# First microseconds of a fused transformer kernel: text projection of batch 0 ahead of the turns, its rest inside the unit loop, and 28 turns of the identity while x is loaded

## What was changed

TensorE turns the identity onto itself 28 times into a bank of PSUM that nobody reads, as soon as the identity is there, and then projects the text of batch 0 only (64 of 256 columns) before the first turns of x. The other 192 columns and the two text rows with Wcw and Wcb are computed in the unit loop (TensorE in the units 13 to 22, copied by VectorE five units later); before, ScalarE did these copies. The turns of batch 0 go by two PSUM banks in place of one, and the normalising, the largest value and the turns of tiles 4 to 7 are put in another order. A sigmoid of two values stands at the start of ScalarE's program, w and b are loaded second, and GpSimd's memset of v_diag stands before the roots. The waits for all of the text (TEXT_DONE) replace those for KC + 2.

```diff
@@ -166,6 +166,7 @@
     RAMP = 12
+    WARM = 28
@@ -179,6 +180,16 @@
     FP0_BANK = (1, 2) * KC
+    TURN0_BANK = (0, 7)
+    NORMALISED_AFTER = ((4, 5), (6,), (7,), ())
+    TURNED_AFTER = ((), (4, 5), (6,), (7,))
+    TEXT_REST = (13, 14, 16, 17)
+    TEXT_ROWS = (18, 20, 21, 22)
+    TEXT_LAG = 5
+    TEXT_DONE = 2 * KC + 2
+
+    def rest_bank(m):
+        return psum[:, 5 + m // 2, m % 2 * (NU - TXT):(m % 2 + 1) * (NU - TXT)]
@@ -333,6 +344,20 @@
 
+        def text_rest(n):
+            for m in (1, 3):
+                if n == TEXT_REST[m] + TEXT_LAG:
+                    V.wait_ge(text_mm, KC + m + 1)
+                    V.wait_ge(early_loaded, NEARLY)
+                    for c in (m - 1, m):
+                        ins = ve.tensor_scalar(TP[:, c, TXT:NU], rest_bank(c), small[:, 1, c:c + 1], None, ALU.add)
+                    ins.then_inc(text_copied, 2)
+            if n == TEXT_ROWS[-1] + TEXT_LAG:
+                V.wait_ge(text_mm, 2 * KC + 2)
+                for r, row in enumerate((cw_row, cb_row)):
+                    ins = ve.tensor_copy(row[:, :], psum[:, 7, r * NU:(r + 1) * NU])
+                ins.then_inc(text_copied, 2)
+
@@ -363,14 +388,18 @@
 
-        for q in range(2):
-            for i in range(q * TPK, (q + 1) * TPK):
-                moments(0, i)
-            aggregate(0, q * TPK, (q + 1) * TPK)
-            for i in range(q * TPK, (q + 1) * TPK - q):
-                normalise(0, i)
-                if i <= TPK:
-                    largest(0, i)
+        for i in range(TPK):
+            moments(0, i)
+        aggregate(0, 0, TPK)
+        for i in range(TPK):
+            if i == TPK - 1:
+                largest(0, 0)
+            normalise(0, i)
+        for i in range(1, TPK):
+            largest(0, i)
+        for i in range(TPK, TPB):
+            moments(0, i)
+        aggregate(0, TPK, TPB)
@@ -379,10 +408,9 @@
                 ramp_add(u, k, k + 1)
-            if k == 0:
-                normalise(0, TPB - 1)
-            else:
-                largest(0, TPK + k)
+            for i in NORMALISED_AFTER[k]:
+                normalise(0, i)
+            largest(0, TPK + k)
@@ -417,6 +445,8 @@
             V.wait_ge(unit_mm, n - 2 - RAMP)
+            if n == TXT:
+                V.wait_ge(text_copied, 2 * KC)
@@ -462,7 +493,8 @@
             A.wait_ge(xnT_filled, i + 1)
-            ac.activation(xnT[:, :, i * P:(i + 1) * P], psum[:, 0, :].rearrange("p (k t) -> p k t", k=KC),
+            ac.activation(xnT[:, :, i * P:(i + 1) * P],
+                          psum[:, TURN0_BANK[i % 2], :].rearrange("p (k t) -> p k t", k=KC),
@@ -471,30 +503,30 @@
 
-        for i in range(TPK):
-            turned(i)
+        A.wait_ge(ident_done, 1)
+        ac.activation(sig[:, :], half_neg[:, 0:2], ACT.Sigmoid)
         A.wait_ge(early_loaded, NEARLY)
         for m in range(KC):
             A.wait_ge(text_mm, m + 1)
-            ac.activation(TP[:, m, :], psum[:, 3 + m, 0:NU], ACT.Identity, bias=small[:, 1, m:m + 1]).then_inc(text_copied, 1)
+            ac.activation(TP[:, m, 0:TXT], psum[:, 3 + m, 0:TXT], ACT.Identity,
+                          bias=small[:, 1, m:m + 1]).then_inc(text_copied, 1)
+        for i in range(TPK):
+            turned(i)
+        for k in range(KC):
+            projected(k)
+            for i in TURNED_AFTER[k]:
+                turned(i)
+            for u in range(SLOTS):
+                ramp_tanh_of(u, k, k + 1)
         A.wait_ge(const_loaded, NCONST)
         ac.activation(sig[:, :], clips[:, :], ACT.Sigmoid).then_inc(gates_done, 1)
         ac.activation(tg[:, :], gates[:, :], ACT.Tanh).then_inc(gates_done, 1)
-        for k in range(KC):
-            projected(k)
-            turned(TPK + k)
-            for u in range(SLOTS):
-                ramp_tanh_of(u, k, k + 1)
         for j in range(KC):
             projected(KC + j)
             for u in range(SLOTS + 2 * j, SLOTS + 2 * j + 2):
                 ramp_tanh_of(u, 0, KC)
         for u in range(SLOTS + 2 * KC, 2 * RAMP):
             ramp_tanh_of(u, 0, KC)
-            if u == 2 * RAMP - 4:
-                for r, row in enumerate((cw_row, cb_row)):
-                    A.wait_ge(text_mm, KC + r + 1)
-                    ac.activation(row[:, :], psum[:, 7, r * NU:(r + 1) * NU], ACT.Copy).then_inc(text_copied, 1)
@@ -516,21 +548,40 @@
     def tensor_A():
-        def text_rows():
-            T.wait_ge(const_loaded, NCONST)
-            for r in range(2):
-                for k in range(KC):
-                    mm = te.matmul(psum[:, 7, r * NU:(r + 1) * NU], small[:, 2 + r, k:k + 1].broadcast_to([P, P]),
-                                   ctx_sb[:, k, :], start=(k == 0), stop=(k == KC - 1))
-                mm.then_inc(text_mm, 1)
+        def text_first(m):
+            T.wait_ge(text_loaded, 32)
+            for k in range(KC):
+                mm = te.matmul(psum[:, 3 + m, 0:TXT], Ws_sb[:, k, m * P:(m + 1) * P], ctx_sb[:, k, 0:TXT],
+                               start=(k == 0), stop=(k == KC - 1))
+            mm.then_inc(text_mm, 1)
+
+        def text_rest(n):
+            for m, at in enumerate(TEXT_REST):
+                if n == at:
+                    T.wait_ge(text_copied, KC)
+                    for k in range(KC):
+                        mm = te.matmul(rest_bank(m), Ws_sb[:, k, m * P:(m + 1) * P], ctx_sb[:, k, TXT:NU],
+                                       start=(k == 0), stop=(k == KC - 1))
+                    mm.then_inc(text_mm, 1)
+            for j, at in enumerate(TEXT_ROWS):
+                r, part = divmod(j, 2)
+                if n == at:
+                    T.wait_ge(const_loaded, NCONST)
+                    T.wait_ge(xnT_copied, TPB)
+                    for k in (2 * part, 2 * part + 1):
+                        mm = te.matmul(psum[:, 7, r * NU:(r + 1) * NU], small[:, 2 + r, k:k + 1].broadcast_to([P, P]),
+                                       ctx_sb[:, k, :], start=(k == 0), stop=(k == KC - 1))
+                    if part == 1:
+                        mm.then_inc(text_mm, 1)
 
         def turn(bi, i):
             t = bi * TPB + i
             T.wait_ge(ident_done, 1)
             T.wait_ge(xn_done, t + 1)
-            T.wait_ge(xnT_copied, t)
+            T.wait_ge(xnT_copied, t if bi else t - 1)
+            bank = 0 if bi else TURN0_BANK[i % 2]
             for k in range(KC):
-                tr = te.transpose(psum[:, 0, k * P:(k + 1) * P], xn[:, t % 3, k * P:(k + 1) * P], ident[:, :])
+                tr = te.transpose(psum[:, bank, k * P:(k + 1) * P], xn[:, t % 3, k * P:(k + 1) * P], ident[:, :])
@@ -608,22 +659,21 @@
 
+        T.wait_ge(ident_done, 1)
+        for i in range(WARM):
+            te.transpose(psum[:, 7, i % KC * P:(i % KC + 1) * P], ident[:, :], ident[:, :])
+        for m in range(KC):
+            text_first(m)
         for i in range(TPK):
             turn(0, i)
-        T.wait_ge(text_loaded, 32)
-        for m in range(KC):
-            for k in range(KC):
-                mm = te.matmul(psum[:, 3 + m, 0:NU], Ws_sb[:, k, m * P:(m + 1) * P], ctx_sb[:, k, :],
-                               start=(k == 0), stop=(k == KC - 1))
-            mm.then_inc(text_mm, 1)
         for k in range(KC):
             project(0, k, 0, KC)
-            turn(0, TPK + k)
+            for i in TURNED_AFTER[k]:
+                turn(0, i)
         for j in range(KC):
             project(0, KC + j, 0, KC)
             ramp_rho(2 * j)
             ramp_rho(2 * j + 1)
-        text_rows()
@@ -650,6 +700,7 @@
                 prep(bi + 1, t)
+            text_rest(n)
@@ -673,6 +724,7 @@
         G.wait_ge(ident_done, 1)
+        gp.memset(v_diag[:, :, :, :], 0.0).then_inc(v_zeroed, 1)
@@ -684,7 +736,6 @@
             root(mv[:, q * TPK:(q + 1) * TPK, 1], rstd0[:, q * TPK:(q + 1) * TPK], TPK, rstd0_done, TPK)
-        gp.memset(v_diag[:, :, :, :], 0.0).then_inc(v_zeroed, 1)
@@ -714,11 +765,11 @@
         load_x(0, 0)
+        for dst, src in ((small[:, 0, :], w), (small[:, 1, :], b)):
+            sp.dma_start(dst, src).then_inc(early_loaded, 16)
         sp.dma_start(ctx_sb[:, :, :], ctxT).then_inc(text_loaded, 16)
         sp.dma_start(Ws_sb, Ws).then_inc(text_loaded, 16)
         sp.dma_start(W_sb[:, :, :], W).then_inc(W_loaded, 16)
-        for dst, src in ((small[:, 0, :], w), (small[:, 1, :], b)):
-            sp.dma_start(dst, src).then_inc(early_loaded, 16)
...
```

More of the change, by code:

```diff
@@ L294, in tail @@
                 if s == at:
-                    V.wait_ge(text_copied, KC + 2)
+                    V.wait_ge(text_copied, TEXT_DONE)
                     V.wait_ge(tail_step, done + ATT_INV + 2 * n)
@@ L564, in rho_sum @@
             T.wait_ge(start_step, 2)
-            T.wait_ge(text_copied, KC + 2)
+            T.wait_ge(text_copied, TEXT_DONE)
             T.wait_ge(tail_step, (bi - 1) * TAIL_STEPS + RHO_MASKED)
```

## The computation

```python
    def _L0_xattn_ref(features, masks, textual_features, q_masks, Ws, W, w, b, Wcw, bcw, Wcb, bcb):
        ...
        txt_proj = jnp.einsum('btd,de->bte', textual_features, Ws)
        feat_proj = jnp.einsum('bfd,de->bfe', features, W)
        h = jnp.tanh(txt_proj[:, None, :, :] + feat_proj[:, :, None, :] + b[None, None, :, :][..., 0, :])
        rho = jnp.einsum('bftd,d->bft', h, w[:, 0])
        ...
        att = jax.nn.softmax(rho, axis=-1)
        txt_h = jnp.einsum('bft,btd->bfd', att, textual_features)
        w_s = jnp.tanh(jnp.einsum('bfd,od->bfo', txt_h, Wcw) + bcw)
        b_s = jnp.tanh(jnp.einsum('bfd,od->bfo', txt_h, Wcb) + bcb)
        return w_s * features + b_s
    ...
    x = x + jnp.tanh(g_xattn[0]) * _L0_xattn_ref(_layernorm(x, axis=-1), mask_BxS_ff1, ctx_1024, mask_BxS2_ik0, ...)
```

## Where the time went without the edit

| what | before |
|---|---|
| median of 3 runs (lowest, highest) | 1945.01 us (1943.3, 1946.8) |
| time of the profiled execution | 1944.79 us |
| its span | 1942.8 us |
| busy: PE, DVE, ACT, POOL | 82%, 88%, 76%, 32% |
| granted TensorE clock, mean | 0.978 of full |
| load of Ws: issued at, median time to landing | 1.79 us, 8.5 us |
| busy in 0 to 30 us: PE, DVE, ACT | 16.05, 14.67, 7.13 us |
| busy in 40 to 45 us: PE; granted clock in 45 to 50 us | 2.88 us; 0.68 |
| busy in 80 to 200 us: PE, DVE, ACT | 84.67, 110.60, 120.00 us |

### Its profile

One profiled execution on the slowest core, in us unless ns is written; L12 is line 12 of the kernel. 1 busy time (PEld: TensorE's weight loads), 2 busy tenths in 40 slices (PEclk: granted clock), 3 DMA queues, 4 the chain that ended last, 5 costly groups with the idle time before them and its releaser, 6 DMA issues.

```text
span 1942.8 us, 24516 instructions
## 1 busy us (share of the span) xinstructions
PE 1597.1 (82%) x9510; PEld 719.8 (37%) x9510; DVE 1711.3 (88%) x2606; ACT 1481.7 (76%) x1105; POOL 613.9 (32%) x480
## 2 busy tenths in 40 slices
PE   6868965788556976786489987999999987899996
PEld 4212211122111321231144434666666653444442
DVE  6889998999999998889689886899999867999997
ACT  4899999999999999999644665454545336888781
POOL 1000000000000000000044225666666644899991
PEclk9999999999999999999889998999999999999999
DMA  5000200011000010000079765233333111122212
GB/s 203 1 1 23 87 12 0 23 52 41 6 1 1 17 49 12 1 3 10 0 248 354 262 221 155 92 115 109 99 115 100 56 55 40 45 77 76 66 55 76
DMA packets 116709, 143.65 MB, mean 74 GB/s; under 512 B 25326, under 2 KB 74606, under 8 KB 116210
## 3 DMA queue, kind: packets, MB, share of 16 engines
q1 hardware_dynamic: 116594, 142.10, 22.1%
HBM read 87.55 MB, written 50.33 MB: 71 GB/s over the span
## 4 chain that ended last, share of the span: by engine, by line
ACT 43%; PE 35%; DVE 13%; POOL 4%; issue 3%; DMA 2%; SPq 0%; DVEq 0%; POOLq 0%; ACTq 0%
ACT unit L514 40%; PE psum L1681 5%; PE psum L1715 5%; PE psum L1018 4%; PE psum L1012 4%; PE psum L1667 3%; DVE unit L423 2%; POOL h L1856 2%; PE psum L1738 2%; PE psum L1691 2%; PE psum L1708 2%; DVE psum L1447 1%; DVE psum L1452 1%; POOL hidden L1873 1%; PE psum L1700 1%
## 5 line engine op out<-in xcount | busy, mean ns | idle before, releaser
L514 ACT ACTIVATE unit<-unit 128x4096 f32<-128x4096 f32 x244 | 857.4, 3608 | 0.5 <-DVE unit L423 0.3
L423 DVE TENSOR_SCALAR unit<-feat_proj,text_proj 128x1024 f32<-128x1024 f32 x976 | 667.2, 746 | 67.1 <-PE psum L639 65.3
L639 PE MATMUL psum<-unit,w_pad 128*32 128x512 f32 x3904 | 474.6, 604 | 234.0 <-ACT unit L514 234.0
L639 PEld LDWEIGHTS psum<-unit,w_pad 128*32 128x32 f32 x3904 | 102.5, 109 | 556.9 <-ACT unit L514 398.7
L680 POOL TENSOR_SCALAR red<-red 128x8 f32<-128x8 f32 x4 | 2.0, 508 | 531.5 <-DVE red L321 531.5
L1738 PE MATMUL psum<-xq_block,w_q 128*128 128x512 bf16 x512 | 123.2, 386 | 14.2 <-ACT h L1614 11.0
L1856 POOL TENSOR_TENSOR h<-h,arow 128x512 f32<-128x512 f32 x104 | 125.8, 1233 | 20.1 <-ACT h L1614 20.1
L680 POOL TENSOR_SCALAR rstd<-mv 128x8 f32<-128x8 f32 (+1 forms) x5 | 1.7, 333 | 411.9 <-DVE mv L216 411.9
L547 PE MATMUL psum<-xnT,W_sb 128*128 128x512 f32 x256 | 125.2, 617 | 2.1 <-ACT xnT L465 2.1
L1589 ACT ACTIVATE scores<-scores 128x1024 f32<-128x1024 f32 x32 | 33.9, 1058 | 114.0 <-POOL scores L1842 114.0
L1873 POOL TENSOR_TENSOR hidden<-hidden,srow 128x2048 f32<-128x2048 f32 x28 | 114.3, 4084 | 9.8 <-DVE hidden_q L1482 9.7
(11 more groups left out here) (256 smaller groups left out, 2754.0 us busy)
## 6 DMA issues: line engine op xcount, KB each, us to landing
h_scratch<-h SPq DMA_DIRECT2D x44, 512.0 KB, 4.8
hin<-h_scratch SPq DMA_DIRECT2D x32, 704.0 KB, 4.6
xin<-in_x SPq DMA_DIRECT2D x8, 1024.0 KB, 6.7
tern_in<-in_w1T SPq DMA_DIRECT2D x16, 512.0 KB, 4.7
tern_in<-in_w2T SPq DMA_DIRECT2D x16, 512.0 KB, 6.2
x<-in_x SPq DMA_DIRECT2D x16, 512.0 KB, 3.7
x_scratch<-x SPq DMA_DIRECT2D x32, 256.0 KB, 2.0
x3in<-x_scratch SPq DMA_DIRECT2D x31, 256.0 KB, 3.0
```

The source lines that it names most:

```text
L423: ins = ve.tensor_scalar(units[:, n % 3, k, :], FP[:, bi % 2, k, :], TP[:, k, n:n + 1], None, ALU.add)
L514: ac.activation(units[:, n % 3], units[:, n % 3], ACT.Tanh).then_inc(unit_tanh, 1)
L639: mm = te.matmul(psum[k * TG:(k + 1) * TG, 3 + 2 * grp + half, :], w_pad[:, k, TG - 1 - tt:2 * TG - 1 - tt], units[:, n % 3, k, half * BAN ...
```

## On the chip

Change in run time: -0.35%.

The changed kernel takes 1938.71 us (median of 5 runs, 1937.28 to 1939.98) against 1945.01 us before (1943.3 to 1946.94, the median of 5 too): 6.3 us less, ratio 0.9965, 95% interval 0.9952 to 0.9977, that is 4.5 to 9.3 us less. The profiled executions differ by 5.3 us in span (1942.8 and 1937.5).

A forecast was written before the change was run, and what follows sets the result against it. It took ScalarE's tanh to bound the unit loop and a chain over several engines the head. Savings 8.6 - 0.5 + 1.2 + 2 - 0.5, about 10.8 us, gave 1934.3 us, 8 in 10 between 1930 and 1939.5.

The forecast's parts named there:

- a gain of the head moves the whole kernel one for one: Unit loop: ScalarE's 17 tanh in 93 to 150 us leave no idle time, so time saved before it shortens everything.
- The first term: Start-up chain: text of 3.5 to 5 us, run earlier, brings the ramp's first tanh near 22.6 us, minus 8.6 us.
- some 2 us: Text projection at the head: takes this much longer if the 28 identity turns fail to keep the clock up.
- The extra half microsecond for two turns in one round: Ramp: the turns of tiles 4 and 5 now stand in one round, plus 0.5 us.
- the clock term of the fifth projection: Ramp: shorter TensorE gaps spare the fifth projection's 5.40 us against 3.60, minus 1.8 us, taken at two thirds, 1.2.
- the text rows: Ramp: 3.65 us of TensorE work leaves the chain, partly overlapped by VectorE and ScalarE, minus 2 us.
- The charge of 0.5 for the work put into the loop: Unit loop: 8 added pieces on idling TensorE and some 1.5 us on VectorE cost plus 0.5 us at most.
- the way to the other side: Units 13 to 22: at low clock, added matmuls exceed the tanh by about 2.5 us; near 1957 us; slower given 0.03.
- The quarter of the columns: Text projection at the head: with 64 of 256 columns, run once Ws landed, 3.5 to 5 us instead of 8.44.

## Afterwards

### Why the prediction was right in sign and too large in size

The cause of the 6.3 us: the start-up chain, which ends where ScalarE's unbroken run of tanh begins, got 5.64 us shorter (that run begins at 87.35 us instead of 92.99), and ScalarE carried this to the end of its loop (last tanh at 945.1 instead of 950.7). The rest, 0.7 us, lies within the interval of the measured gain (4.5 to 9.3 us). The 5.64 us have three parts, read from the two traces.

- **The order of the head, 2.31 us.** Before, the text projection stood behind four turns (TensorE's transposes of tiles of x, 11.6 to 18.3 us), the first of which waited for normalised x and the others for ScalarE's copies out of the one bank, and took 8.44 us. Now it starts at 10.79 us, when its weights Ws have landed, and takes 7.09. So the first projection of x starts 4.3 us earlier (at 22.23 instead of 26.53 in the chains of waits), but takes 5.45 us and not 3.45, as the clock is still low; the first tanh of the ramp (the first 12 text rows, done in half units ahead of the loop) moves from 31.23 to 28.92.
- **The fifth projection, net 1.45 us.** Of the eight projections of x in the ramp the fifth took 5.40 us, with the granted clock at 0.50 from 45 to 48 us, after TensorE had stood still for 2.1 us; now the gap is 1.1 us, the clock stays at 1.00 and it takes 3.70. Two turns in one round of the ramp gave 0.25 of the 1.70 back.
- **The text rows out of the ramp, 1.88 us.** With the rows put back into the ramp alone, the way from the first tanh to the loop took 60.30 us instead of 58.43.

The prediction, which summed 8.6 - 0.5 + 1.2 + 2 - 0.5 to 10.8 us, judged by its steps (the traces give 2.31 - 0.25 + 1.70 + 1.88 - 0):

- That a gain of the head moves the whole kernel one for one was right. In six changed kernels (the change itself, four variants of it, and the kernel before with 60 turns of the identity) the loop started 3.15 to 12.29 us earlier than before, and the time fell, against the kernel before measured beside each, by as much within 1.1 us. With 60 turns of the identity in place of 28, the loop starts 12.29 us earlier and the time is 1932.88 us, 13.04 below the 1945.92 of the kernel before beside it.
- The first term failed. It forecast a text projection of 3.5 to 5 us, an end of the turns near 17.5 us and a first tanh near 22.6, a gain of 8.6. These are lengths for a TensorE at its upper clock; the changed kernel ran text, turns and most of the first projection at 0.50: 7.09, 3.59 and 5.45 us. With 60 turns of the identity, which last until 10.7 us, the same instructions took 3.52 us for the text and 3.69 for the projection, and the first tanh came at 22.28. So the order of events and the lengths were right for the upper clock; what was wrong was to count on that clock, and to price its loss, in a side remark, at "some 2 us" of the text. It cost 3.57 us in the text, 1.23 in the stretch of the turns and 1.76 in the first projection, and with 0.08 of a later start 28.92 - 22.28 = 6.64. In a run without any turns of the identity, where the first projection took 3.69 us, the same difference was 4.56.
- What it missed in the diff: the 28 turns of the identity last from 1.72 to 6.72 us, and Ws lands at 10.76. TensorE stood still for 4.08 us, and the clock fell to 0.50 in that gap. This was to be had from the profile before: Ws landed near 10.3 us there, and the four matmuls that turn one tile took 1.09 us at the start and 0.60 later, by which 28 of them last 4.2 to 7.6 us (an estimate); and the gap of 2.1 us ahead of the fifth projection had been followed by a clock of 0.50. So the 28 were worth nothing that could be measured: without them the text took 7.06 us and the kernel 1937.61 (ratio 0.9955, 0.994 to 0.997, against 0.9965, 0.9952 to 0.9977).
- The extra half microsecond for two turns in one round was 0.25, the clock term of the fifth projection 1.70 (forecast 1.2: 1.8 taken at two thirds), the text rows 1.88 (forecast 2). The charge of 0.5 for the work put into the loop was nothing: TensorE's waiting fell from 22.6 to 9.9 us between 93 and 150 us, ScalarE's stayed at 0.0. So the way to the other side that it named, added matmuls that outgrow the tanh and end near 1957 us, did not open either.
- The quarter of the columns was counted as the reason for a short text. Behind the wait for Ws it saved nothing that these runs can tell: with all 256 columns first the clock came back at about 15.9 us, within the text, which took 9.72 us, and not at 20.7 or 25.8 as with 64; the turns behind it ran faster, and the kernel took 1939.29 us, the same within the intervals. With the clock up it does shorten the text: 32 matmuls took 6.91 us with 256 columns and 3.52 with 64.

TensorE stood still for 4.08 us, and the clock read 0.50 from 8.8 us on. The Trainium skill, "TensorE: Matmul & The Clock Gate", section "Why this matters for your kernels", says to avoid idle gaps of TensorE between bursts of matmuls, since the clock goes back to half rate. This case's trace agrees. The gap of 2.1 us before the fifth projection of the kernel before was followed by 0.50 too, within the projection; the gap of 1.1 us in the changed kernel was not.

What the runs can't settle is how much of the 2.31 us is chance. The text ran at the slow pace (7.06 to 7.09 us) in all three runs with 64 columns in which TensorE had no work just ahead of it, but the clock rose at about 25.8 us in the changed kernel's profile and at about 20.7 in the run with the text rows put back into the ramp, which has the same head, and the first projection took 5.45 and 3.69 us; the two first tanh are 1.86 us apart. The five times of the changed kernel spread over 2.7 us. Nor did any run take out the second bank for the turns, the new order of VectorE's work, the early sigmoid or the early load of w and b alone; that the place of the text, and not one of these, makes up the head's gain is read from the chain and not shown by experiment.

### What to carry to other kernels

Filler matmuls keep TensorE's clock up only if they reach the real work: compare their end with the landing of what the work waits for. The 28 turns stopped 4.08 us short and were worth nothing measurable; 60 of them, which ended as the weights landed, took the kernel from 1938.71 to 1932.88 us. Price a stretch that will follow a wait at both clocks, with every instruction in it, before it is summed; and find where an unbroken engine begins (here ScalarE's loop): the start of that run, not the total of work removed, is what the change is worth.

### What the runs showed of the hardware

Turns of the identity do lift the clock. TensorE by stretches in the kernel before with 60 turns:

```profile
2.00:4.00 2.00, 2.00 (x11) 1.00 0.86 241
4.00:5.00 1.00, 1.00 (x8) 1.00 1.02 362
5.00:6.00 1.00, 1.00 (x12) 1.00 0.97 385
```

Their pace doubles from 5.5 to 12 in a microsecond, and the text behind them and the turns of x takes 6.91 us instead of 8.44. In the Trainium skill, "TensorE: Matmul & The Clock Gate", section "Part 4: PE-mode transpose", the full clock is said not to engage for turns; here the measurement decides, and it did engage for float32 turns of 128x128.

The column of the granted clock reads 1.00 in these rows from the start, at either pace, so in these traces it is no evidence ahead of its first change; the pace of equal instructions is. In the kernel without turns of the identity it reads 1.00 during a text projection of 7.06 us, which the changed kernel shows at 0.50 with 7.09.

How long the slow stretch lasts varied: under the same head the clock came back at 25.8 us in one profile and at 20.7 in another, and one projection took 5.45 and 3.69 us. The Trainium skill, "TensorE: Matmul & The Clock Gate", section "What's actually happening", has it that the number of slow matmuls at the start of a kernel varies from run to run; this case's slow stretch, which follows a wait, varied likewise.

At the low clock 64 columns cost what 256 cost at the high one: 32 matmuls took 7.09 us (0.22 each) and 6.91 us (0.22 each); at the high clock 64 columns took 3.52 (0.11 each). The first of these is the changed kernel, the second and third have 60 turns of the identity, in the kernel before and in the changed one.
